# Both heads' products with V in one block per pair, in an attention and grouped-experts kernel

## The diff under test

All products of a pair's probabilities and V are issued together, in the odd head of the following pair, at the place where key tiles 1 to 3 were; the place in the even head is empty. The waits that key tile 0 had move with it. After the last pair one call takes the place of two.

```diff
-            def head_outputs(pair, keys):
+            def head_outputs(pair):
 
                 b, p = pair // NPAIR, pair % NPAIR
-                pe.wait_ge(pt_copied, 6 * pair + (4 if keys[0] == 0 else 6))
-                if keys[0] == 0:
-                    need(pe, z_lo, pair)
-                    if p == 0:
-                        pe.wait_ge(aux_free, aux_at["v0", b, NT - 1] + 1)
-                    if p == HALF:
-                        pe.wait_ge(aux_free, aux_at["v1", b, NT - 1] + 1)
-                for j in keys:
+                pe.wait_ge(pt_copied, 6 * pair + 6)
+                need(pe, z_lo, pair)
+                if p == 0:
+                    pe.wait_ge(aux_free, aux_at["v0", b, NT - 1] + 1)
+                if p == HALF:
+                    pe.wait_ge(aux_free, aux_at["v1", b, NT - 1] + 1)
+                for j in range(NT):
                     for head in range(2):
                         n = SEQ - j * P
                         f = (2 * p + head) * DH
                         last = pe.matmul(z_bank[64 * head:64 * head + 64, j * P:SEQ], v_sb[:, j, f:f + DH],
                                          pt_sb[:, pair % 2, head, PT_AT[j]:PT_AT[j] + n],
                                          start=(j == 0), stop=(j == NT - 1))
-                if keys[-1] == NT - 1:
-                    last.then_inc(z_ready, 1)
+                last.then_inc(z_ready, 1)
...
                     if h % 2 == 1 and pair > 0:
-                        head_outputs(pair - 1, (1, 2, 3))
+                        head_outputs(pair - 1)
...
                     if head > 0:
                         transposes(head - 1, (2,))
-                    if h % 2 == 0 and pair > 0:
-                        head_outputs(pair - 1, (0,))
...
             transposes(last_head, (0, 1, 2))
-            head_outputs(last_pair, (0,))
-            head_outputs(last_pair, (1, 2, 3))
+            head_outputs(last_pair)
```

## The computation

```python
x = L0_attn_x                                    # (8, 512, 256) float32
def attn(x):                                     # 16 heads of 64
    k, q, v = (einsum(W_K, x), einsum(W_Q, x), einsum(W_V, x))
    scores = einsum('biph,biqh->biqp', k, q)     # causal mask, S = 512
    a = softmax(masked(scores) / sqrt(64), axis=-1)
    z = einsum('biph,biqp->biqh', v, a)
    return einsum('df,bqf->bqd', W_O, z_flat)
def ffn(x):                                      # 8 experts, top 2, width 128
    gates = softmax(x @ gate_w); topk_g, topk_i = top_k(gates, 2)
    h = gelu(x @ w1 + b1); y = h @ w2 + b2       # each expert
    return sum of y over the chosen experts * topk_g.sum(-1)
x = x + attn(layernorm(x))
x = x + ffn(layernorm(x))
```

## Where the time went without the edit

| | before |
|---|---|
| median of 3 runs | 1099.15 us (1094.73 to 1104.69) |
| profiled execution, its own time | 1093.48 us |
| its span | 1091.4 us |
| mean granted TensorE clock | 0.988 |
| TensorE products (PE) busy | 1007.4 us, 92% |
| ScalarE (ACT) busy | 778.2 us, 71% |
| VectorE (DVE) busy | 732.3 us, 67% |
| GpSimd (POOL) busy | 445.3 us, 41% |
| PE busy from 160 to 280 us | 116.83 of 120 us, granted clock 1.00 |
| products into `z_bank`, L1327, whole kernel | 166.8 us, x1024 |
| PE waiting for ScalarE's `pt_sb` copy, before L1309 | 16.1 us in total |

### Profiler output for the unedited kernel

The page is one execution under the profiler, slowest core; times in us unless marked ns, Lnnn a source line. Parts: engine busy times, 40 slices in busy tenths (PEclk is TensorE's granted clock), DMA queues, the critical chain, the costliest instruction groups (busy, mean ns, idle before and its releaser), DMA issues.

```text
span 1091.4 us, 19658 instructions
## 1 busy us (share of the span) xinstructions
PE 1007.4 (92%) x6394; PEld 802.4 (74%) x6394; DVE 732.3 (67%) x2258; ACT 778.2 (71%) x1984; POOL 445.3 (41%) x732
## 2 busy tenths in 40 slices
PE   4999999999999999999999999999999996899883
PEld 3777777777777777777777877777777674788772
DVE  5666566767665767666667677668666886676665
ACT  5897878776877777777877787778776876475331
POOL 2332324324433353235332642263325333355775
PEclk9999999999999999999999999999999998999997
DMA  6511202112211121112111221121112173366255
GB/s 212 155 40 40 56 23 51 29 38 59 59 40 39 55 63 40 40 45 73 40 39 31 68 55 28 36 78 39 40 39 78 40 214 97 102 212 201 92 179 154
DMA packets 41940, 82.35 MB, mean 75 GB/s; under 512 B 5680, under 2 KB 21872, under 8 KB 41840
## 3 DMA queue, kind: packets, MB, share of 16 engines
q1 hardware_dynamic: 37232, 68.51, 22.0%
q0 software_dynamic: 4608, 12.59, 3.6%
HBM read 24.95 MB, written 22.54 MB: 44 GB/s over the span
## 4 chain that ended last, share of the span: by engine, by line
PE 69%; DVE 10%; ACT 7%; POOL 4%; DMA 4%; issue 4%; SPq 3%; POOLq 0%; DVEq 0%; ACTq 0%
PE kq_bank L1242 16%; PE aux_bank L1242 14%; PE sc_bank L1295 12%; PE z_bank L1327 11%; PE pt_bank L1309 10%; POOL v_sb L546 4%; ACT pt_sb L612 3%; DVE s_sb L843 3%; ACT s_sb L600 2%; DMA xnT<-grouped_x 2%; DVE q_stk L832 2%; PE aux_bank L1338 1%; PE aux_bank L1271 1%; DVE pt_sb L1139 1%; PE sc_bank L1416 1%
## 5 line engine op out<-in xcount | busy, mean ns | idle before, releaser
L462 POOL TENSOR_SCALAR s_sb<-s_sb,row_inv 128x512 f32<-128x512 f32 x488 | 254.7, 539 | 509.9 <-DVE row_inv L852 508.9
L600 ACT ACTIVATE s_sb<-s_sb,neg_max 128x512 f32<-128x512 f32 (+3 forms) x512 | 282.3, 555 | 12.0 <-DVE neg_max L843 6.4
L843 DVE CUSTOM_DVE_ANT_0 s_sb<-sc_bank,mask 128x512 f32<-128x512 f32 (+3 forms) x512 | 220.4, 487 | 82.2 <-PE sc_bank L1295 80.8
L612 ACT ACTIVATE pt_sb<-pt_bank 128x512 f32<-128x512 f32 (+1 forms) x384 | 199.2, 519 | 49.5 <-PE pt_bank L1309 48.1
L1242 PE MATMUL kq_bank<-xnT,w_split 128*128 128x512 f32 x786 | 212.8, 406 | 4.5 <-DVE k_dup L822 1.5
L1309 PE MATMUL pt_bank<-ident,s_sb 128*128 128x128 f32 x1280 | 188.3, 278 | 20.9 <-ACT pt_sb L612 16.1
L1295 PEld LDWEIGHTS sc_bank<-k_dup,q_stk 128*128 128x128 f32 x1024 | 171.4, 189 | 24.2 <-issue 3.4
L1295 PE MATMUL sc_bank<-k_dup,q_stk 128*128 128x512 f32 (+3 forms) x1024 | 177.0, 315 | 3.0 <-DMA k_dup<-k_dup 3.0
L1242 PEld LDWEIGHTS kq_bank<-xnT,w_split 128*128 128x128 f32 x786 | 138.9, 190 | 53.1 <-issue 14.8
L1309 PEld LDWEIGHTS pt_bank<-ident,s_sb 128*128 128x128 f32 x1280 | 140.8, 141 | 42.5 <-issue 29.2
L1327 PE MATMUL z_bank<-pt_sb,v_sb 128*64 128x512 f32 (+3 forms) x1024 | 166.8, 447 | 0.4 <-issue 0.4
(11 more groups left out here) (194 smaller groups left out, 1101.5 us busy)
## 6 DMA issues: line engine op xcount, KB each, us to landing
k_dup<-k_dup SPq DMA_DIRECT2D x128, 256.0 KB
xnT<-grouped_x SPq DMA_DIRECT2D x31, 256.0 KB, 2.7
grouped_y<-pt_sb SPq DMA_DIRECT2D x31, 256.0 KB, 2.1
x_sb<-x SPq DMA_DIRECT2D x8, 512.0 KB, 7.4
y<-x_sb SPq DMA_DIRECT2D x7, 512.0 KB, 3.5
v_sb<-w SPq DMA_DIRECT2D x8, 256.0 KB, 4.3
grouped_x<-mask SPq DMA_DIRECT2D x8, 256.0 KB, 2.9
grouped_x<-mask SPq DMA_DIRECT2D x1, 1792.0 KB, 8.5
```

Source lines behind the costliest of these rows:

```text
L462: last = pool.tensor_scalar(s, s, row_inv[:, head % 2, t:t + 1], 1.0, ALU.mult, ALU.mult)
L600: act.activation(s, s, ACT.Exp, bias=neg_max[:, head % 2, t:t + 1], scale=-1.0, accum_out=row_sum[:, head % 2, t:t + 1]).then_inc(exp_done, 1)
L612: act.activation(pt_sb[:, pair % 2, head % 2, at:at + width], pt_bank[n % 2][:, 0:width], ACT.Copy)\
L843: dve.tensor_tensor_reduce(out=s_sb[:, head % 2, S_AT[t]:S_AT[t] + n], in0=sc_bank[unit][:, at:at + n], in1=mask[:, SEQ - n:SEQ], scale=-S ...
```

## Timing with the edit

Change in run time: +1.3%.

The changed kernel takes 1112.97 us (median of 12 runs, 1106.38 to 1120.29) against 1098.74 us for the kernel before (12 runs, 1092.52 to 1104.78): ratio 1.0132, 95% interval 1.0096 to 1.0167. It is slower by 1.3%, where 1,094 us and a slight gain had been forecast. The profiled execution took 1115.07 us, with a span of 1113.0 us and a mean granted clock of 0.970; before it was 0.988.

The account below looks back on a forecast made before the run. TensorE, about 97% busy at full clock, was taken to bound the attention stage, some 860 of 1,091 us. Terms 21 + 5 - 10 - 3 - 8 gave about 5 us faster; forecast 1,094 us, range 1,084 to 1,104 us.

Parts of the forecast that it names:

- what merging saves: Products of a pair's probabilities and V: one of two block entries goes, saving 0.33 us per pair, 21 us over 64 pairs.
- The two parts that had been named for the saving: 64-column products: about 0.2 us on top per block, and 0.31 us from transposes against 0.13 us before an ordinary product.
- the longer wait of the logits: Logits unit, already waiting 0.77 us for ScalarE's copy, waits 1.1 us longer without the product ahead: 8 us over 7 batches.
- The step that failed: Logits unit's longer wait for ScalarE's copy, counted as 8 us lost over 7 batches, with TensorE getting its full clock.
- the places unit: Odd heads: the places unit waits likewise, and the longer block there hides some 0.85 us, 5 us over 6 batches.
- the waits in even heads: Next q product waits for VectorE's k part: 0.6 us lost in 16 heads, 10 us; 3 us in V-unit heads.
- The strongest way to the other side: Even heads' probabilities also come too late for the next transposes: up to 8 us net, 1,107 us; slower by over 1%: 0.12.

## Afterwards

### Why the prediction was wrong

**The main cause.** The move of the products of key tile 0 out of the even head took away the work that filled the wait ahead of the gate's logits in head 14. That wait, for ScalarE's copy of V, grew from 0.77 to 1.78 us, and behind it come sixteen matmuls of 16 columns each, which take 1.8 us. In each of the six batches that have this wait (1 to 6) the granted clock of the changed kernel then fell to half, 1.2 GHz, for 3.4 or 6.8 us. In the profiled execution that is 34.1 us at half clock where the kernel before had none in these batches. Heads 14 and 15 take 16.55 us when the clock holds (measured with an unneeded q product put into the wait of the changed kernel) and took 0.46 us longer for each microsecond at half clock, 15.9 us over the six batches, of the 19.4 us by which attention grew. With the change made in that one pair of eight alone the kernel took 1108.71 us, ratio 1.0149; with it made everywhere but there it took 1094.76 us, ratio 1.0013. With the wait filled by the unneeded product, time at half clock in these batches went from 34.1 to 6.8 us and attention from 905.3 to 895.0 us in the profiled executions; the timed ratio of 1.0103 (1.0045 to 1.0160) is not clearly below the 1.0132 of the changed kernel.

Over timed runs the part of the clock is smaller than in the profiled one. The mean clock fell by 0.011, from 0.983 to 0.972, and a line through 13 runs of the kernel before gives 0.92 us for each 0.001 of clock (its ends: 1106.25 us at 0.971, 1090.13 at 0.989). By that line, an estimate, 0.011 is worth 10.5 us of the 16.4 us between the mean of these 13 runs and the mean of the changed kernel's, and 5.9 us are left. The run with the change in the logits' pair alone lies 6.0 us above the line, the one with the wait filled 5.4 us, and the one with the change everywhere but there 0.3 us. Beside its own runs of the kernel before, whose clocks are not on record, the changed kernel was 14.2 us slower. So falls of the clock also happen in the kernel before, in some executions more than in others; in the changed kernel the profiled execution has one at the same place in each of six batches.

The Trainium skill, in "TensorE: Matmul & The Clock Gate", under "A second HAM failure mode: psum-queue depth-cycling", describes a kernel in which short idle times between groups of matmuls come often enough for the clock to swing between its two levels. This case's trace agrees in kind, though here it is one idle time of 1.78 us per batch: a clock of 0.50 follows it, and 1.00 comes back 3.4 or 6.8 us later.

**Right: what merging saves.** One block for two was expected to save 0.33 us per pair. The blocks of key tile 0 and of key tiles 1 to 3 took 1.01 + 1.44 us from start to start, the merged one takes 2.31 us, and one entry of about 0.18 us (0.31 us from the transposes to such a block, 0.13 us to an ordinary product) is gone. The two parts that had been named for the saving, these 0.18 us and about 0.2 us on top of each block, add up to 0.38 us and not to 0.33 us. The pairs of heads 2 and 3, and 10 and 11, whose output projections hide every wait, took 0.35 us less each, so the size holds where nothing else waits. The Trainium skill, in "TensorEngine Tiling (Array Packing)", under "Key Properties", says that changing the tiling mode drains TensorE. The products with V use 128x64 tiles and their neighbours 128x128; the 0.18 us longer step into such a block in the trace agrees with it.

**Right: the longer wait of the logits, as a wait.** It was expected to grow by 1.1 us and grew by 1.01 us, in six batches and not in the seven counted (in batch 7 the logits do not wait), 6.1 us in all. **Wrong: what it costs.** The step that failed put this term at 8 us, a wait and no more, with the granted clock taken for a constant because it had been 1.00 through all of attention. The heads 14 and 15 together were expected to take 0.8 us more per batch. Without a fall they do (0.87 us); with a fall of 3.4 us they took 2.4 us more and with one of 6.8 us 4.1 us more, 21.1 us over the six batches where about 5 us had been counted.

**Mis-sized: the places unit.** In head 1 the longer block was to hide 0.85 us of TensorE's wait for the tokens' places. That wait only fell from 0.97 to 0.76 us. The end of that chain on VectorE came 12.65 us after the start of head 0 before and 12.50 us after it now: it moved with the start of the pair of heads and not with head 1's, which came 0.82 us sooner. Heads 0 and 1 together took 0.16 us less, where 1.2 us (0.33 and 0.85) had been counted. That is 5 us or more that did not come.

**Mis-sized in detail, about right in sum: the waits in even heads.** Those for VectorE's k part and those beside a V product were expected to eat 13 us of shortening in all. In head 8 TensorE waits 0.6 us and in head 12 0.4 us for the k part, near the 0.6 us foreseen, but head 8 shortened only by 0.3 us of a possible 1.19, and the pair 8 and 9 lost 0.6 us where 0.3 had been counted; heads 12 and 13 lost 0.03 us where 0.3 had been counted. The pairs 4 and 5, and 6 and 7, with V products in their even heads, took 0.09 and 0.05 us less where 0.35 us were possible. Together these four pairs fell 1.9 us short of what merging could save in each middle batch. The measured idle time for `k_dup` is 12.4 us against 1.5 us before.

**The sum without the clock.** Per batch of the middle: -0.16, -0.35, -0.09, -0.05, +0.60, -0.35, +0.03 and +0.87 us by pairs of heads, +0.50 us; over the whole of attention 19.4 - 15.9 = 3.5 us slower, where 5 us faster had been counted. So the sign would have been wrong without the clock too. With 3.5 us the time would have been about 1,102 us, inside the range; with the 5.9 us that the line through the timed runs leaves it would have stood at the upper edge, so it took the clock to carry it clearly out. The strongest way to the other side that had been named, probabilities that come too late for the next head's transposes, did not happen: TensorE's waits ahead of the transposes went from 16.1 to 13.8 us.

**What stays open.** With a wait of 0.77 us ahead of the logits no fall followed in twelve cases (six in the kernel before, six with the change everywhere but in the logits' pair); with 1.78 us one followed in ten of twelve (six of six in the changed kernel, four of six with the change in the logits' pair alone); with the wait filled and 0.15 us left, in two of six. Why it comes in some of these cases and not in others was not found. Nor is it shown that the narrow matmuls are needed for it: in five of the ten cases the clock fell less than 1 us after the first of them, and in one trace it fell 1.0 us after a wait of 1.73 us ahead of a full-width product, while two other waits of that kind, of 1.8 and 1.99 us, were followed by no fall. Why the mean clock of the changed kernel, 0.972, is below that of the change in the logits' pair alone, 0.977, was not isolated; with 4 runs of the latter, two at 0.981 and two near 0.972, it may be scatter. The difference between the 5.9 us left over in the timed runs and the 3.5 us in the trace, and the falls in batch 0 and after the attention stage, which differ from profile to profile, were not taken apart.

### What to carry to other kernels

A granted clock of 1.00 through a stage of a profile is not a constant that a new schedule inherits. Before work is moved away from a place where the tensor engine waits, consider that the longer wait may cost the clock, and with it more than the wait itself: here 1.0 us more of wait cost up to 3.2 us through the clock. Merging two blocks of another tile shape saved 0.35 us per pair here, and it lengthened one head at the expense of its neighbour, so count every head of the period with its own unit; six of the eight even heads turned all or part of the shortening into a wait.

### What the runs showed that had not been expected

- The granted clock fell after a logits unit in batches 1 to 6 in three kernels, each time for 3.4 or 6.8 us. The five long falls began 0.25 to 0.89 us after the first narrow matmul, the seven short ones 2.2 to 3.2 us after it.
- Each microsecond at half clock cost 0.46 to 0.47 us in heads 14 and 15 in all three kernels that had such falls (15.9 of 34.1, 8.0 of 17.1, 3.1 of 6.8 us). Half a microsecond would be lost if all that TensorE does took twice as long.
- Adding six unneeded full-width products ahead of the logits, 1.5 us of work per batch, made attention 10 us shorter in the trace (895.0 against 905.3 us).
- The 13 runs of the unchanged kernel took 1090.13 to 1106.25 us, and the longer ones have the lower mean clock (0.989 down to 0.971); all lie within 2.3 us of one line through time and clock.
